# Expert layer: second weights of all eight experts read once, second product in one full-precision pass

## The edit

All eight `w3` are loaded once, in two transfers on ScalarE's queue, into one tile `w3all` that is not split. The second product is four float32 matmuls in place of twelve; the expert's number stands in the address of the weights, read into a TensorE register for each block. The loops over blocks on TensorE are unrolled. The hidden rows are copied unsplit. ScalarE rounds `w12`, and VectorE takes the remainder, in two halves, and the up product waits for each half. Tiles are placed anew.

```diff
-            def load_down(n, u, again=True):
-                e = nc.sync.value_load(expi[0:1, bass.ds(n, 1)], min_val=0, max_val=NE - 1)
-                if again:
-                    sp.wait_ge(s_f3, n - 1)
-                sp.dma_start(w3raw[u][:], w3[bass.ds(e, 1)].rearrange("a (k p) h -> p (a k) h", p=128)).then_inc(s_f3r[u], 16)
...
                 gather(n + 2)
-                pool.wait_ge(s_f3h, n + 1)
-                nc.gpsimd.tensor_tensor(w3l[u][:], w3raw[u][:], w3h[u][:].bitcast(F32), ALU.subtract).then_inc(s_f3, 1)
...
             norm2(BLK - 2)
+            act.wait_ge(s_htl, 2 * BLK)
+            for i, (e0, e1) in enumerate(W3_PARTS):          # ((0, 2), (2, 8))
+                act.dma_start(w3all[:, e0:e1], w3[e0:e1].rearrange("e (k p) h -> p e k h", p=128)).then_inc(s_f3r[i], 16)
             norm2(BLK - 1)
...
-                nc.scalar.activation(w12h[u][:], w12raw[u][:], ACT.Copy).then_inc(s_fh, 1)
+                for c in (0, 3):
+                    nc.scalar.activation(w12h[u][:, c:c + 3], w12raw[u][:, c:c + 3], ACT.Copy).then_inc(s_fh, 1)
...
-                nc.scalar.activation(hidh[:], bank(3)[:, 0:FH].rearrange("p (k n) -> p k n", k=FC), ACT.Copy).then_inc(s_hh, 1)
+                nc.scalar.activation(hidT[:], bank(3)[:, 0:FH].rearrange("p (k n) -> p k n", k=FC), ACT.Copy).then_inc(s_hh, 1)
...
-                dve.wait_ge(s_fh, n + 1)
-                nc.vector.tensor_tensor(w12l[u][:], w12raw[u][:], w12h[u][:].bitcast(F32), ALU.subtract).then_inc(s_fl, 1)
+                for c in (0, 3):
+                    dve.wait_ge(s_fh, n * 2 + c // 3 + 1)
+                    nc.vector.tensor_tensor(w12l[u][:, c:c + 3], w12raw[u][:, c:c + 3], w12h[u][:, c:c + 3].bitcast(F32), ALU.subtract).then_inc(s_fl, 1)
...
-                nc.vector.tensor_tensor(hidl[:], bank(3)[:, 0:FH].rearrange("p (k n) -> p k n", k=FC), hidh[:].bitcast(F32),
-                                        ALU.subtract).then_inc(s_hl, 1)
...
-                nc.vector.tensor_copy(w3h[u][:], w3raw[u][:]).then_inc(s_f3h, 1)
...
-                        for i, (q, w) in enumerate(((hidh, w3h), (hidh, w3l), (hidl, w3h))):
-                            ins = nc.tensor.matmul(bank(4 + c)[:, 0:HALF], q[:, k, :], w[u][:, k, HALF * c:HALF * c + HALF],
-                                                   start=(k == 0 and i == 0), stop=(k == FC - 1 and i == 2))
+                        ins = nc.tensor.matmul(bank(4 + c)[:, 0:HALF], hidT[:, k, :],
+                                               w3all[:, bass.ds(e, 1), k, HALF * c:HALF * c + HALF].rearrange("p e h -> p (e h)"),
+                                               start=(k == 0), stop=(k == FC - 1))
...
+            for i in range(2):
+                pe.wait_ge(s_f3r[i], 16)
+            for n in range(1, SB):
+                expert_at.append(expert_of(n))               # values_load of expi[n] on TensorE
+                up(n, n % 2)
+                if n + 1 < SB:
+                    turn_rows(n + 1, (n + 1) % 2, (n + 1) // 2)
+                down_projection(n - 1, expert_at[n - 1])
+                turn_hidden(n)
+            down_projection(SB - 1, expert_at[SB - 1])
```

More of the change, by code:

```diff
@@ L271, in build @@
         w12raw = [at("w12raw0", [128, K, 2 * FH], F32, O_X), None]
-        w3raw = [at("w3raw0", [128, FC, D], F32, O_X + 12288), None]
         w12h = [at("w12h0", [128, K, 2 * FH], F32R, O_X + 18432), None]
         w12l = [at("w12l0", [128, K, 2 * FH], F32R, O_X + 30720), None]
-        w3h = [at("w3h0", [128, FC, D], F32R, O_X + 43008), None]
-        w3l = [at("w3l0", [128, FC, D], F32R, O_T + 43008), None]
-        r_f = Region(O_T + 49152, ARENA)
+        r_f = Region(O_V + 18432, O_V + 57536)
         w12raw[1] = r_f("w12raw1", [128, K, 2 * FH], F32)
-        w3raw[1] = r_f("w3raw1", [128, FC, D], F32)
         w12h[1] = r_f("w12h1", [128, K, 2 * FH], F32R)
         w12l[1] = r_f("w12l1", [128, K, 2 * FH], F32R)
[L282 to L285, removed]
+        w3all = at("w3all", [128, NE, FC, D], F32, O_V + 57536)
+        r_f = Region(O_V, O_V + 18432)
         xgh = r_f("xgh", [128, 2, K, 128], F32R)
         xgl = r_f("xgl", [128, 2, K, 128], F32R)
+        rhot = r_f("rhot", [128, BLK, 128], F32)
+        xg = at("xg", [128, 2, D], F32, O_X + 12288)
+        r_f = Region(O_X + 43008, O_X + 49152)
         gate = r_f("gate", [128, FH], F32)
         hid = r_f("hid", [128, FH], F32)
-        hidh = r_f("hidh", [128, FC, 128], F32R)
-        hidl = r_f("hidl", [128, FC, 128], F32R)
+        hidT = r_f("hidT", [128, FC, 128], F32)
         yb = r_f("yb", [128, 2, D], BF16)
@@ L447, in build @@
         s_f3r = sems("s_f3r", 2)
+        W3_PARTS = ((0, 2), (2, NE))
         s_fh = sem("s_fh")
         s_fl = sem("s_fl")
-        s_f3h = sem("s_f3h")
-        s_f3 = sem("s_f3")
         s_g = sems("s_g", 2)
@@ L460, in build @@
         s_hh = sem("s_hh")
-        s_hl = sem("s_hl")
         s_y = sem("s_y")
@@ L613, in load_up @@
                 if again:
-                    sp.wait_ge(s_fl, n - 1)
+                    sp.wait_ge(s_fl, n * 2 - 2)
                 sp.dma_start(w12raw[u][:, :, 0:FH], w1[bass.ds(e, 1)].rearrange("a (k p) h -> p (a k) h", p=128)).then_inc(s_fr[u], 16)
                 sp.dma_start(w12raw[u][:, :, FH:2 * FH], w2[bass.ds(e, 1)].rearrange("a (k p) h -> p (a k) h", p=128)).then_inc(s_fr[u], 16)
-            def load_down(n, u, again=True):
-                e = nc.sync.value_load(expi[0:1, bass.ds(n, 1)], min_val=0, max_val=NE - 1)
-                if again:
-                    sp.wait_ge(s_f3, n - 1)
-                sp.dma_start(w3raw[u][:], w3[bass.ds(e, 1)].rearrange("a (k p) h -> p (a k) h", p=128)).then_inc(s_f3r[u], 16)
             for u in range(2):
                 load_up(u, u, again=False)
-            load_down(0, 0, again=False)
             load_up(2, 0)
-            load_down(1, 1, again=False)
             with sp.Fori(1, SB // 2) as i:
@@ L632, in _ @@
                     load_up(n, 1 - u)
-                    load_down(n - 1, u)
-            load_down(SB - 1, 0)
             for b in range(BLK):
@@ L704, in _ @@
             for n in range(SB):
-                u = n % 2
                 gather(n + 2)
-                pool.wait_ge(s_f3h, n + 1)
-                nc.gpsimd.tensor_tensor(w3l[u][:], w3raw[u][:], w3h[u][:].bitcast(F32), ALU.subtract).then_inc(s_f3, 1)
             for i in range(2):
@@ L1466, in expert_gate, with expert_turn @@
                 nc.vector.tensor_tensor(hid[:], gate[:], bank(2)[:, FH:2 * FH], ALU.mult).then_inc(s_hd, 1)
-            def expert_hidden(n):
-                dve.wait_ge(s_hh, n + 1)
-                nc.vector.tensor_tensor(hidl[:], bank(3)[:, 0:FH].rearrange("p (k n) -> p k n", k=FC), hidh[:].bitcast(F32),
-                                        ALU.subtract).then_inc(s_hl, 1)
[L1473 to L1476, removed]
-                nc.vector.tensor_copy(w3h[u][:], w3raw[u][:]).then_inc(s_f3h, 1)
-            def expert_turn(n, u, i, rows=True, parts=True):
+            def expert_turn(n, u, rows=True, parts=True):
                 expert_gate(n)
@@ L1482, in expert_turn @@
                     rows_parts(n + 1, 1 - u)
-                expert_hidden(n)
-                if rows:
-                    expert_down_parts(n + 1, 1 - u, i + 1 if u else i)
                 if parts:
@@ L1489, in _ @@
             expert_parts(0, 0)
-            expert_down_parts(0, 0, 0, used=False)
             rows_parts(0, 0)
@@ L1494, in _ @@
                 for u in range(2):
[L1495 to L1498, removed]
+                    expert_turn(i * 2 + u, u)
+            expert_turn(SB - 3, 0)
+            expert_turn(SB - 2, 1, parts=False)
+            expert_turn(SB - 1, 0, rows=False, parts=False)
             for b in range(BLK):
@@ L1875, in up @@
                 pe.wait_ge(s_gl, n + 2)
-                pe.wait_ge(s_fl, n + 1)
                 for k in range(K):
+                    if k % 3 == 0:
+                        pe.wait_ge(s_fl, n * 2 + k // 3 + 1)
                     for i, (q, w) in enumerate(((xgh, w12h), (xgh, w12l), (xgl, w12h))):
@@ L1886, in turn_hidden, with expert_of, down_projection @@
                 ins.then_inc(s_ht, 1)
[L1888 to L1891, removed]
+            def expert_of(n):
+                return nc.values_load(expi[0:1, n:n + 1], engines=[nc.tensor.engine], min_val=0, max_val=NE - 1,
+                                      skip_runtime_bounds_check_because="the expert of a block is a count of at most NE - 1, limited just above")
+            def down_projection(n, e):
+                pe.wait_ge(s_hh, n + 1)
+                if n >= 1:
                     pe.wait_ge(s_yb, n)
@@ L1902, in _ @@
             pe.sem_inc(s_y, 2)
+            pe.wait_ge(s_route, EXPERTS)
+            expert_at = [expert_of(0)]
             turn_rows(0, 0, 0)
```

## What the kernel has to compute

```python
route = softmax(h @ router_w + router_b); max_prob = max(route); max_ind = argmax(route)
for e in range(8):
    xe = where(max_ind == e, x, 0)
    oe = silu(xe @ w1[e]) * (xe @ w2[e]) @ w3[e]   # w1, w2: 768 x 256, w3: 256 x 768
    out = out + where(max_ind == e, oe, 0)
out = out.astype(bfloat16) * max_prob
```

## Where the time went without the edit

| what | value |
|---|---|
| time, median of 3 runs | 1361.55 us (1361.08 to 1364.64) |
| profiled execution: its own time, its span | 1362.36 us, 1360.6 us |
| TensorE busy over the span | 1178.5 us (87%) |
| VectorE, ScalarE, GpSimd busy over the span | 748.3, 545.0, 198.2 us |
| loads of w12 (17 blocks, two each) | 34 x 768 KB, landing after 7.2 us (median) |
| loads of w3 (17 blocks) | 17 x 768 KB, landing after 8.7 us (median) |

### One profiled run, no edit

How to read it: one execution, slowest core, us unless ns; L and a number is a source line. 1 busy time by engine, 2 the same in 40 slices (tenths; PEclk the granted TensorE clock), 3 DMA queues, 4 the chain that set the end, 5 groups by cost and what they waited for, 6 DMA issues and landing times.

```text
span 1360.6 us, 20621 instructions
## 1 busy us (share of the span) xinstructions
PE 1178.5 (87%) x6888; PEld 978.0 (72%) x6888; DVE 748.3 (55%) x1318; ACT 545.0 (40%) x1151; POOL 198.2 (15%) x86
## 2 busy tenths in 40 slices
PE   2599999999999989989799997999899994878770
PEld 1487878787878876656378886888899993667560
DVE  5845363535353458888956764121244545877852
ACT  1233343434343538888845231122322222454530
POOL 1002020202020020000012210000000002666733
PEclk9999999999999989999999998999899995999985
DMA  6241010101000201120313110131201115888836
GB/s 162 99 163 36 0 35 0 35 0 35 0 0 0 69 29 64 44 79 28 114 43 111 60 38 23 59 92 47 82 9 68 49 52 182 296 289 302 291 113 175
DMA packets 87547, 114.73 MB, mean 84 GB/s; under 512 B 5550, under 2 KB 74740, under 8 KB 87241
## 3 DMA queue, kind: packets, MB, share of 16 engines
q1 hardware_dynamic: 80993, 94.29, 21.2%
q10 hardware_dynamic: 3544, 11.19, 2.1%
q0 software_dynamic: 2960, 8.62, 2.0%
HBM read 91.53 MB, written 22.54 MB: 84 GB/s over the span
## 4 chain that ended last, share of the span: by engine, by line
PE 76%; DVE 9%; issue 5%; ACT 5%; DMA 2%; SPq 1%; POOL 1%; ACTq 1%; DVEq 0%; POOLq 0%
PE PS L1555 15%; PE PS L1780 10%; PE PS L1818 9%; PE PS L1798 9%; PE PS L1761 5%; PE PS L1743 5%; PE PS L1632 4%; PE PS L1879 3%; PE PS L1582 3%; PE PS L1605 2%; PE PS L1622 2%; ACT w12h L966 2%; DVE w12l L1455 2%; DVE qbias L1278 1%; PE PS L1834 1%
## 5 line engine op out<-in xcount | busy, mean ns | idle before, releaser
L1555 PE MATMUL PS<-XTh,wh 128*128 128x512 f32 (+1 forms) x324 | 120.7, 373 | 3.3 <-DVE wl L1131 3.3
L1366 DVE TENSOR_SCALAR ohk<-plus,ekey 128x500 bf16<-128x500 f16 x350 | 107.7, 346 | 27.8 <-PE PS L1761 18.9
L1555 PE MATMUL PS<-XTh,wl 128*128 128x512 f32 (+1 forms) x324 | 119.3, 368 | 0.0
L1555 PE MATMUL PS<-XTl,wh 128*128 128x512 f32 (+1 forms) x324 | 119.3, 368 | 0.0
L1455 DVE TENSOR_TENSOR w12l<-w12raw,w12h 128x3072 fp32r<-128x3072 f32 x17 | 90.4, 5316 | 22.2 <-ACT w12h L966 22.2
L699 POOL DMA_INDIRECT xg<-xn_scratch,tok x17 | 47.7, 2806 | 364.8 <-DVE tok L1198 347.1
L1761 PE MATMUL PS<-ohk,ohl 128*128 128x500 bf16 x350 | 85.6, 380 | 10.9 <-DVE ohk L1366 5.9
L1818 PE MATMUL PS<-w2h,hth 128*125 128x384 f32 x240 | 83.2, 347 | 4.8 <-DVE htl L1413 4.8
L1818 PE MATMUL PS<-w2l,hth 128*125 128x384 f32 x240 | 82.1, 342 | 0.0
L1818 PE MATMUL PS<-w2h,htl 128*125 128x384 f32 x240 | 82.0, 342 | 0.0
L902 ACT ACTIVATE ohl<-dist,ones 128x128 bf16<-128x128 bf16 x200 | 69.7, 393 | 21.8 <-PE PS L1761 20.5
(11 more groups left out here) (314 smaller groups left out, 2854.7 us busy)
## 6 DMA issues: line engine op xcount, KB each, us to landing
w12raw<-in_L_ffn_w_dram SPq DMA_DIRECT2D x34, 768.0 KB, 7.2
w3raw<-in_L_ffn_w_dram SPq DMA_DIRECT2D x17, 768.0 KB, 8.7
w1raw<-in_L_gnn_W_dram SPq DMA_DIRECT2D x12, 384.0 KB, 3.8
w2raw<-in_L_gnn_W_dram SPq DMA_DIRECT2D x8, 576.0 KB, 5.1
xt_scratch<-XTh ACTq DMA_DIRECT2D x1, 3750.0 KB, 12.5
xt_scratch<-XTl ACTq DMA_DIRECT2D x1, 3750.0 KB, 21.1
res_scratch<-rows SPq DMA_DIRECT2D x10, 375.0 KB
msg<-in_x_dram SPq DMA_DIRECT2D x6, 625.0 KB
```

The costliest lines, as they stand in the source:

```text
L1366: nc.vector.tensor_scalar(ohk[:, u, :], plus[:, 0:BLK * DB], ekey[:, bass.ds(tile + u, 1)], float(-BLK * DB * b), ALU.subtract, ALU.is_equ ...
L1555: ins = nc.tensor.matmul(where[:, 0:c1 - c0], w[:, n, k, :], xt[:, k, c0:c1], start=(k == 0 and w is wh and xt is XTh), stop=(k == K - 1 a ...
```

## Forecast, written ahead of the run

VectorE set much of the 9.79 us turn; TensorE would bound next at 8.85 us (5.11 + 3.0 + 0.45 + 0.3). Saving 0.94 us over sixteen turns, 15 us, less half a microsecond, net 14.5: 1347 us, 1335 to 1358.

## Measured

New time over old: 0.9774, so faster.

The kernel takes 1331.74 us (median of 4 runs, 1330.07 to 1332.56) against 1362.12 us before in the same comparison: 30.4 us less, ratio 0.9774 (95% interval 0.976 to 0.9789). The forecast was 1347 us, 1335 to 1358. The profiled execution took 1332.16 us, its span is 1330.4 us.

The account below looks back on a forecast made before the run.

Parts of the forecast that it names:

- The stall: Expert blocks: VectorE's subtraction for the up weights' low part takes 5.41 us, not 3.36; GpSimd's w3 subtraction hindering it, 2.05 us.
- TensorE would lead next: Expert blocks: VectorE's loop falls to an estimated 7 us a turn and no longer leads; TensorE leads at 8.85 us.
- the length of TensorE's turn: Expert blocks: a turn becomes 8.85 us instead of 9.79, saving 0.94 us, 15 us over sixteen turns.
- up product and row transposes: TensorE's turn in the expert blocks: these take 5.11 us from start to start.
- The hidden transposes and the expert's number: TensorE's turn: an estimated 0.45 us for the hidden transposes and about 0.3 us for the expert's number.
- The second product: Expert blocks: four full-precision matmuls of 384 columns at 0.75 us each take 3.0 us, against 2.12 us for twelve.
- The last block: End of the expert blocks: its second product is exposed, so it costs about half a microsecond more.
- The feared way to the other side: Number reading, computed addresses and unrolled instructions cost TensorE 1.2 us a turn more than allowed, about 1366 us; slower 0.05.
- Halving ScalarE's rounding: Expert blocks: halving the rounding lets VectorE's subtraction start about 1.4 us earlier.

## Afterwards

### Why the gain was twice the forecast

The main cause of the measured 30.4 us is that GpSimd no longer subtracts in the expert blocks, so that VectorE's subtraction for w12l, the remainder of the up weights w12, no longer stands still behind it. With that subtraction alone cut to 32 of its 1536 columns, and nothing else taken out of the old kernel but the term that it feeds, the time fell by 21.0 us, from 1361.34 to 1340.35 us; with a subtraction of 1408 columns on GpSimd, whose result nobody uses, put into the new kernel it went back to 1361.58 us. The stall was read rightly from the profile before; what would limit the turns after it was not. Point by point:

- The forecast said that w12l, 5.41 us, would take about 3.36 us once GpSimd's subtraction was gone. It takes 3.43 us in two halves. The two engines exclude each other in time: of 2.2 us in which w12l overlapped the old subtraction it lost 2.05 us, and in a run where GpSimd's instruction came 0.06 us after w12l, 32 columns took GpSimd 3.41 us where they otherwise took 0.25 us. The Trainium skill, "SBUF — State Buffer", section "Who interferes with whom", says that a VectorE instruction with two inputs in SBUF contends with a GpSimd instruction that reads SBUF, that the port pair they share is an exclusive lock, and that the order of issue decides who blocks. These numbers agree with it, in both orders.
- The forecast said that TensorE would lead next and that VectorE no longer would. This holds for one turn of each pair. TensorE's waits in the blocks fell from 27.8 to 3.7 us, but the other turn is set by ScalarE's rounding and VectorE behind it.
- The step that failed is the length of TensorE's turn, its work for one block of rows: forecast 8.85 us, measured 7.97 on average. Over sixteen turns that is 14.1 us of the 15.3 us between forecast and measured time. Of its terms, up product and row transposes were right (5.11 us). The second product was put at 3.0 us and takes 2.60. The hidden transposes and the expert's number were put at 0.75 us together, neither with a row behind it. In the turn without a wait they add nothing: the second product, 2.60 us from 1208.30 us on, is over at 1210.90, and the next up product starts at 1210.89. So this turn takes 7.70 us. The other turn of the pair takes 8.22 us, because the path over ScalarE and VectorE, which the forecast had as no longer leading, ends later than TensorE's own work.
- The second product was scaled by columns from a mean of 0.50 us for 256 columns. That mean holds products that stood alone: where ten of them stand in a row (twenty records from 107.11 us on, kernel before) they take 4.50 us, 0.45 us each, and scaling from there gives 2.70 us for four products of 384 columns. The Trainium skill, "FP8 and Floating Point Precision", section "TensorE Precision Notes", says that true float32 takes four passes. An estimate by that page, sixteen passes of 384 columns at the cadence of the three-pass product, 2.12 us for twelve matmuls, would have been 2.83 us. The trace agrees with four passes: 2.60 us over sixteen is 0.16 us, against 0.18 us a matmul of the old product.
- The last block was put at half a microsecond more. From the last gate product to the end of the span it took 43.0 us after and 43.4 before.
- The number in the address costs nothing that can be measured: fixed at one expert, the new kernel took 1329.80 us, ratio 0.9772 against 0.9774. The feared way to the other side, address and instruction stream, did not happen: the turn came out shorter than forecast. The unrolled loops were not tried by themselves.
- Halving ScalarE's rounding was counted as a start 1.4 us earlier, on a path that would no longer lead. It still shares the lead: without the halves the new kernel took 1339.36 us, 7.6 us more (10 us by ratio). The chain of each pair of turns goes once through ScalarE's rounding and VectorE's remainder, so a microsecond there costs half a microsecond a turn.
- Between the 1340.35 us with the subtraction cut short and the 1339.36 us of the new kernel without halves lies all the rest: full precision, w3 read once, no cast and no subtraction on the hidden rows, the computed address. It comes to about 1 us, less than the intervals resolve. It may hide terms of both signs, which were not separated. One is the second product, 0.47 us a turn longer. Another is the old loads: with the subtraction cut short, VectorE waited 12.9 us for w3 to land and loads of 10.4 to 12.1 us stood on the chain, so the stall by itself may be worth more than 21.0 us. w3 loads put back into the new kernel for 14 of the 17 blocks, 688 KB each on average and with nobody waiting for them, left the time at 1330.88 us, so the saved traffic as such, without a wait, gave nothing that shows.
- TensorE's clock was left out. Before, its granted clock was 0.92 in the blocks from 1200 to 1261 us and one up product of a pair took 6.0 us; after, with most of the waits gone, the clock is 1.00 from 1200 to 1240 us and it takes 4.46 us. The forecast's 5.11 us came from a turn at the faster clock, a choice it gave no reason for, so that this term was right by luck. With the GpSimd subtraction cut short the clock was 1.00 as well (1200 to 1240 us). Where the subtraction with the unused result brought waits back, the clock fell to 0.91, and a pair of turns grew by 4.49 us though VectorE lost only 3.06 in it.

What stays open: the new kernel with the unused GpSimd subtraction took 1352.2 to 1353.7 us in three of its ten executions and 1361.3 to 1363.2 us in seven. The mean granted clock of TensorE was 0.954 to 0.962 in the three, 0.945 to 0.947 in six of the seven and 0.954 in the last. That points to the clock; but the one trace is of the second group, so it is not shown.

### What to carry to other kernels

Before counting an engine as idle, look for overlaps in time between VectorE instructions with two inputs in SBUF and GpSimd instructions that read SBUF: the same VectorE instruction at two durations in one trace (3.36 and 5.41 us here) gives the stall away. Cost the next limit from a row of the same shape and check what overlaps on that engine: transposes and register work between two long products showed nothing of an assumed 0.75 us in the turn without a wait. And follow the chain over as many turns as the buffers are deep; a step that lies on it in every second turn still counts by half.

### What was not expected of the hardware

GpSimd and VectorE delay each other by whole instructions even when the one is tiny: 32 columns took 3.41 us for 0.25. DMA engines at a share of 1.02 and 357 GB/s, against 0.82 and 274 GB/s, added no time where nothing waited for the extra transfers. And waits seem to cost TensorE more than their length: waits of up to 2.7 us went with a granted clock of 0.92 and up products of 6.0 us in place of 4.46, while waits of at most 0.6 us, with the subtraction cut short, went with a clock of 1.00 from 1200 to 1240 us. That the waits bring the clock down is read from these runs side by side, in which more than the waits differs.
